# More FFN weight blocks copied to bf16 ahead of use, and other transfers placed anew, in a transformer layer on eight cores

**Profile.** One profiled execution on the slowest core, in us unless ns is written; L12 is line 12 of the kernel. 1 busy time (PEld: TensorE's weight loads), 2 busy tenths in 40 slices (PEclk: granted clock), 3 DMA queues, 4 the chain that ended last, 5 costly groups with the idle time before them and its releaser, 6 DMA issues.

```text
span 2302.1 us, 44185 instructions; the slowest of 8 cores (2277.5 to 2302.1 us)
## 1 busy us (share of the span) xinstructions
PE 2189.2 (95%) x15525; PEld 1396.1 (61%) x15688; DVE 1073.7 (47%) x2189; ACT 693.6 (30%) x1342; POOL 361.8 (16%) x600
## 2 busy tenths in 40 slices
PE   5899999989999999999999899999999999999997
PEld 4566664556646565566544448678677686775443
DVE  5677765666666766665653131121211212211467
ACT  3444552345515553345411101121211212211000
POOL 1111110112102221122112101102111021011321
PEclk8999999999999999999999899999999999999999
DMA  7999979799879779697885789799999899997997
GB/s 129 183 182 198 172 149 217 210 218 224 201 183 234 203 170 191 216 248 189 156 290 186 178 268 191 169 203 213 231 210 225 172 195 206 212 205 189 315 286 279
DMA packets 118766, 477.60 MB, mean 207 GB/s; under 512 B 14223, under 2 KB 14239, under 8 KB 107335
## 3 DMA queue, kind: packets, MB, share of 16 engines
q0 software_dynamic: 84848, 307.93, 66.7%
q1 hardware_dynamic: 33696, 166.74, 20.8%
HBM read 530.65 MB, written 158.86 MB: 300 GB/s over the span
## 4 chain that ended last, share of the span: by engine, by line
PE 76%; DMA 12%; DVE 6%; issue 4%; ACT 1%; POOL 1%; DVEq 0%; SPq 0%; ACTq 0%; POOLq 0%
PE ps L762 15%; PE ps L805 15%; PE ps L473 10%; PE ps L773 9%; PE ps L486 8%; PE ps L447 7%; PE ps L458 6%; DVE FW L1157 2%; DMA wr<-wb 2%; DMA wv<-wv_t 2%; DMA xp<-x_own 1%; DMA xs<-zero,zidx 1%; DMA xst<-xs 1%; PE ps L698 1%; DMA xb<-x_own 1%
## 5 line engine op out<-in xcount | busy, mean ns | idle before, releaser
L473 PE MATMUL ps<-wv,xT 128*128 128x256 bf16 x2048 | 242.8, 278 | 22.9 <-DMA wv<-wvb 9.1
L805 PE MATMUL ps<-wr,gb 128*128 128x512 bf16 x1124 | 249.4, 381 | 8.5 <-DMA wr<-wb 4.6
L762 PE MATMUL ps<-xg,wr 128*128 128x256 bf16 x2048 | 246.1, 274 | 4.8 <-ACT eos L1117 4.8
L1097 ACT ACTIVATE sil<-ps 128x256 bf16<-128x256 f32 (+2 forms) x160 | 74.7, 470 | 573.5 <-PE ps L762 487.6
L773 PE MATMUL ps<-xg,wr 128*128 128x0 bf16 x2048 | 245.0, 273 | 0.0
L458 PE MATMUL ps<-xT,wq 128*128 128x512 bf16 x978 | 231.9, 379 | 7.5 <-DVE qt L1222 3.7
L1511 DVE TENSOR_TENSOR gb<-sil,ps 128x256 bf16<-128x256 bf16 (+1 forms) x128 | 62.4, 488 | 368.8 <-PE ps L762 284.8
L473 PEld LDWEIGHTS ps<-wv,xT 128*128 128x128 bf16 x2048 | 200.6, 100 | 52.5 <-issue 26.0
L486 PE MATMUL ps<-wo,ob 128*128 128x512 bf16 x996 | 224.3, 379 | 6.9 <-DVE y L1362 3.1
L447 PE MATMUL ps<-xT,wk 128*128 128x512 bf16 x983 | 223.2, 379 | 3.2 <-DMA wk<-wkb 0.7
L762 PEld LDWEIGHTS ps<-xg,wr 128*128 128x128 bf16 x2048 | 200.6, 98 | 30.1 <-issue 5.1
(11 more groups left out here) (187 smaller groups left out, 2630.1 us busy)
## 6 DMA issues: line engine op xcount, KB each, us to landing
wr<-w_t POOLq DMA_DIRECT2D x176, 512.0 KB, 27.2
wr<-wb POOLq DMA_DIRECT2D x64, 512.0 KB, 17.3
wb<-w_t POOLq DMA_DIRECT2D x48, 512.0 KB
wv<-wvb POOLq DMA_DIRECT2D x42, 512.0 KB
wk<-wkb POOLq DMA_DIRECT2D x40, 512.0 KB
wq<-wqb POOLq DMA_DIRECT2D x40, 512.0 KB, 7.8
y1d<-y SPq DMA_DIRECT2D x20, 1024.0 KB, 8.0
xst<-xs SPq DMA_DIRECT2D x40, 512.0 KB, 20.5
```

The source lines that it names most:

```text
L473: ins = t.matmul(self.ps[:, b, (i % 2) * 256:(i % 2 + 1) * 256], self.x_of(q)[:, k, i * 128:(i + 1) * 128], self.wv[:, k * 256:(k + 1) * 2 ...
L762: ins = t.matmul(self.ps[:, bk, 0:w], self.wr[c % NRING][:, k * 128:(k + 1) * 128], rhs, start=(k == 0), stop=(k == 15))
L805: ins = t.matmul(self.ps[:, bk, :], lhs, self.wr[c % NRING][:, dg * 512:(dg + 1) * 512], start=(ic == 0), stop=(ic == 7))
L1097: a.activation(self.sil[n % 2][:, 0:w], self.ps[:, self.bank[0, b, ic, s], 0:w], AF.Silu).then_inc(self.a_sil, 1)
```

**Starting point.**

- time, median of 3 runs (range): 2305.18 us (2300.76 to 2307.29)
- profiled execution's own time: 2303.72 us
- its span on the slowest core; on all cores: 2302.1 us; 2277.5 to 2302.1 us
- TensorE matmul busy: 2189.2 us (95%)
- VectorE, ScalarE, GpSimd busy: 1073.7, 693.6, 361.8 us
- loads of ring buffers from fp32, of 512 KB each: 176, median 27.2 us from issue to landing
- loads of ring buffers from the bf16 copies: 64, median 17.3 us
- copies to bf16: 48
- loads of `xst`, 512 KB each: 40, median 20.5 us

**Computes.**

```python
x = x + attention(layernorm(x))    # q, f, v projections, chunked GLA, rmsnorm, Wo
xf = layernorm(x)
weights, idx = top_k(softmax(xf @ gate_w.T), 2)
h = einsum('td,eid->eti', xf, w1)
g = silu(h) * einsum('td,eid->eti', xf, w3)
eo = einsum('eti,edi->etd', g, w2)
y = einsum('etd,te->td', eo, comb)               # comb: the two weights of each token
z = silu(xf @ ws1.T) * (xf @ ws3.T) @ ws2.T      # shared expert
x = x + y + z
```

**Modification.** The list of copied blocks grows from 48 to 62: two blocks fewer of the shared expert (14 of its 24), six blocks of each expert in place of four. Of these, 56 are copied in attention: 15, 23 and 18 in passes 2, 3 and 4 (before 10, 20 and 18). Six follow in the first shared block, ahead of its ring loads 18 to 23, with a semaphore of their own. The fifth tile of each expert is now fetched by an indirect DMA of GpSimd's queue that leaves out rows past the expert's count; its buffer is zeroed once. The transposes for the first expert move from before the first shared output tile to before the fourth. Five accumulator loads move from the output part of expert 2 to the ends of experts 1 to 5. The stores of `y1` are split into four.

```diff
-CASTS = [(8, _j) for _j in range(8, 24)] + [(_e, _j) for _e in range(NX) for _j in (5, 11, 17, 23)]
+CASTS = [(8, _j) for _j in range(10, 24)] + [(_e, _j) for _e in range(NX) for _j in (3, 7, 11, 15, 19, 23)]
-CAST_AT = {_g: 5 if _g in (48, 64) else 1 for _g in range(48, 78)}
-CAST_AT.update({_g: 3 if _g == 32 else 1 for _g in range(32, 47, 2)})
+EARLY = 56
+CAST_AT = {_g: 5 if _g in (48, 64) else 2 if _g in (52, 56, 60, 68) else 1
+           for _g in range(32, 77) if _g != 47}
...
-            if b < NX:
+            if 0 < b < NX:
                 self.pe_xg(t, b)
             for tt in range(4 if 0 < b < NB - 1 else 8):
+                if b == 0 and tt == 3:
+                    self.pe_xg(t, 0)
                 self.pe_down(t, b, tt)
...
+        v.tensor_tensor(self.zo[:, :], self.zq[:, :], self.ze[:, :], OP.add)
+        self.dve_then(v, v.tensor_tensor(self.zg[:, :], self.zq[:, :], self.zc[:, :], OP.is_ge))
+        self.dve_then(v, v.scalar_tensor_tensor(self.row5[:, :], self.zg[:, :], FAR, self.zo[:, :], OP.mult, OP.add))
...
+                    v.memset(self.xst[4][:, :], 0.0)
...
+    def pool_row5(self, p, e):
+        if e:
+            p.wait_ge(self.t_xg, 5 * e)
+        else:
+            p.wait_ge(self.d_zero[1], 16)
+            for i in range(3):
+                p.wait_ge(self.d_sc[i], 32 * len(range(i, 16, 3)))
+        p.indirect_dma_start(self.xst[4][:, :], None, self.xs[:, :],
+                             bass.IndirectOffsetOnAxis(self.row5[:, e:e + 1].bitcast(U32), 0),
+                             bounds_check=self.limit, oob_is_err=False).then_inc(self.d_xst[4], 16)
...
-            p.wait_ge(self.d_cast, 16 * len(CASTS))
+            if n < EARLY:
+                p.wait_ge(self.d_cast, 16 * EARLY)
+            else:
+                p.wait_ge(self.d_cast_late, 16 * (len(CASTS) - EARLY))
...
+            if 18 <= c < 24:
+                self.pool_cast(p, ncast)
+                ncast += 1
             if c == 25:
                 self.pool_empty(p)
+                self.pool_row5(p, 0)
+            if c % 24 == 22 and 0 < c // 24 < NX:
+                self.pool_row5(p, c // 24)
...
     def sp_y1(self, s, n):
-        s.wait_ge(self.v_y1, 4 * (n + 1))
-        s.dma_start(self.y1d[n * 128:(n + 1) * 128, :], self.y1[n % 2][:, :]).then_inc(self.d_y1[n % 2], 16)
+        for dg in range(4):
+            sl = slice(dg * 512, (dg + 1) * 512)
+            s.wait_ge(self.v_y1, 4 * n + dg + 1)
+            s.dma_start(self.y1d[n * 128:(n + 1) * 128, sl], self.y1[n % 2][:, sl]).then_inc(self.d_y1[n % 2], 16)
...
-        for j in range(5):
+        for j in range(4):
             self.sp_xst(s, 0, j)
...
-                if e == 2:
-                    self.sp_acc(s, 8 + tt)
+                if 1 <= e <= 5 and tt == 4:
+                    self.sp_acc(s, 7 + e)
```

More of the change, by code:

```diff
@@ L229, in __init__ @@
         self.zidx = at("zidx", [128, 16], I32, o + 5728)
+        self.zq = at("zq", [128, NX], F32, o + 5792)
+        self.zg = at("zg", [128, NX], F32, o + 5824)
+        self.row5 = at("row5", [128, NX], I32, o + 5856)
         self.rows = at("rows", [128, 8], I32, o + 5376)
@@ L294, in __init__ @@
         self.d_cast = sem("d_cast")
+        self.d_cast_late = sem("d_cast_late")
         self.p_iota = sem("p_iota")
@@ L1321, in dve_empty @@
     def dve_empty(self, v):
-        v.wait_ge(self.p_iota, 6)
+        v.wait_ge(self.p_iota, 7)
         self.dve_then(v, v.tensor_scalar(self.zc[:, :], self.cnt[:, :], float(CAP), None, OP.min))
@@ L1500, in dve_mix, with dve_xg @@
                                OP.add).then_inc(self.v_mix, 1)
+    def dve_xg(self, v, e):
+        for j in range(5):
+            n = 5 * e + j
+            v.wait_ge(self.t_xg, n + 1)
+            v.tensor_copy(self.xg[e % 2][:, 8:16, j * 128:(j + 1) * 128],
+                          self.pbf(self.bank["xg", n, 1]).rearrange("p (k t) -> p k t", t=128)
+                          ).then_inc(self.v_xg, 1)
     def dve_ffn(self, v):
@@ L1527, in dve_ffn @@
                         self.dve_mix(v, T)
-            if b < NX:
-                for j in range(5):
[L1530 to L1534, removed]
+            if 0 < b < NX:
+                self.dve_xg(v, b)
             if b == 0:
                 for tt in range(nt):
+                    if tt == 3:
+                        self.dve_xg(v, 0)
                     y = self.acc[ABUF[tt]]
@@ L1677, in pool_cast @@
     def pool_cast(self, p, n):
-        p.dma_start(self.wb[n, :, 0:D], self.ffn_weight(*CASTS[n])).then_inc(self.d_cast, 16)
+        p.dma_start(self.wb[n, :, 0:D], self.ffn_weight(*CASTS[n])).then_inc(
+            self.d_cast if n < EARLY else self.d_cast_late, 16)
     def pool_chunk(self, p, c):
@@ L1728, in pool_program @@
         self.pool_wk(p, 1)
-        for tile, step, mult in ((self.zp, 0, 5), (self.zb, 128, 1), (self.zw, -16, 1), (self.ze, CAP, 0)):
-            p.iota(tile[:, :], [[step, NX]], base=0, channel_multiplier=mult,
+        for tile, step, base, mult in ((self.zp, 0, 0, 5), (self.zb, 128, 0, 1), (self.zw, -16, 0, 1),
+                                       (self.ze, CAP, 0, 0), (self.zq, 0, 512, 1)):
+            p.iota(tile[:, :], [[step, NX]], base=base, channel_multiplier=mult,
                    allow_small_or_imprecise_dtypes=True).then_inc(self.p_iota, 1)
@@ L1810, in sp_x @@
         if n >= 2:
-            s.wait_ge(self.d_y1[n % 2], 16 * (n // 2))
+            s.wait_ge(self.d_y1[n % 2], 64 * (n // 2))
             s.wait_ge(self.v_xn2, n - 1)
@@ L1829, in sp_acc @@
         elif b < 2:
-            s.wait_ge(self.d_y1[b], 16 * 8)
+            s.wait_ge(self.d_y1[b], 64 * 8)
             s.wait_ge(self.v_xn2, 15 + b)
@@ L1945, in sp_program @@
                 self.sp_acc(s, a + 5)
-            if a < 5:
+            if a < 4:
                 self.sp_xst(s, 1, a)
```

**Outcome.** Slower: a run takes 0.92% more time than it did.

The kernel became slower: 2322.84 us (median of 5, 2316.64 to 2335.45) after 2305.18 us (median of 5 on the same chip, 2300.76 to 2307.36). The ratio is 1.0092, with a 95% interval of 1.007 to 1.0113, or +18 us.

The account below looks back on a forecast made before the run. The prediction took TensorE to bound the kernel, its idle time being many short waits. Its terms, 9 + 9 - 3 = 15 us won, gave 2290 us, 8 times in 10 between 2273 and 2303 us.

Parts of the forecast that it names:

- the charge for the added copies: Attention passes 2 and 3: eight more copies, some 20 us of transfers, charged as a 3 us loss.
- The 9.1 us that TensorE already waited for the v weights: Attention passes 2 and 3: TensorE's existing 9.1 us loss to v weights, cited beside the added copies.
- The way to the other side: Copies queued ahead of attention weights and empty-row zeroing lengthen waits beyond the FFN's gain: about 2314 us; slower given 0.10.
- the 9 us for the later transposes: First shared block: three output tiles of other work cover the first expert's transposes' wait for gathered rows; about 9 us won.
- The other 9 us: FFN, full DMA engines: most of 4.6 us (ring weights), 4.8 us (eviction buffer) and half the clock's 3.6 us go.

**Why the prediction was wrong.**

Forecast was 2290 us, 0.7% less; measured was 2322.84 us, 0.9% more.

**The main cause is pass 2 of attention, which makes 15 copies in place of 10 and grew from 266.9 to 290.8 us.** Those five copies alone, put into the kernel before, gave a ratio of 1.0074 (2314.90 us, against a median of 2296.27 us for the kernel before on that chip; pass 2 at 289.6 us). The changed kernel with pass 2's ten copies of before gave 0.9953 (2287.22 us, pass 2 at 264.2 us). Between the two output projections of pass 2 the DMA engines were busy for 0.93 of the time before the change and 0.99 after it. The copies stand in one queue with the reloads of the attention weights, and TensorE waited for these: its idle time in that stretch rose from 10.4 to 22.2 us on core 0, with 14.6 us of waits for the v weights in place of 5.0. The mean granted clock fell from 0.98 to 0.96, and the same matmuls were busy 5 to 7 us longer (7.2 us by the kernel before, where some records are missing, and 4.8 us by the kernel with pass 2's ten copies). Of pass 2's copies 14 stand between the projections in place of 7, since two old ones moved there as well; the runs don't part their share from that of the five new ones. Nor do they part the order in the queue from the load on the engines.

**The step that failed** is the charge for the added copies: eight more copies in passes 2 and 3 were put at "some 20 us of transfers", and of these 3 us were charged. Pass 2 alone grew by 23.9 us for five of them; the other three, in pass 3, cost 0.5 us. The charge was wrong twice. First, a copy was priced by the 512 KB that it writes, 2.4 us at 215 GB/s; each of the five cost pass 2 4.8 us (23.9 / 5) and kept the 16 engines busy for an estimated 6 us (some 29 us for five, from the shares of busy time over the pass). Second, the transfers were taken to lie beside TensorE's work, and in pass 2 they came onto the path. The prediction read the DMA share of a full stretch in the FFN and priced relief there by it, and names no share for the passes that were to take the copies. The trace before has it: 0.93 for pass 2, against 0.77 and 0.82 in stretches of passes 3 and 4. The 9.1 us that TensorE already waited for the v weights was placed in passes 2 and 3 and read as a small item; it is the sum over the whole span, and 5.0 us of it stand in pass 2 on core 0.

**The way to the other side** was named, with 2314 us, and slower was given a chance of 0.10. Its first half, copies ahead of the attention weights, is what happened. Its second, a late zeroing of the empty rows, did not show: the first shared block took 174.1 us, 7.1 us less than before.

**The FFN's gain came in full on the core that was read, and in part at the median.** Of the 9 us for the later transposes, 7.1 us came at the median of the cores and 9.6 us (183.7 to 174.1) on the core that the prediction read; with the transposes moved alone the block took the same 174.1 us. The other 9 us, for the weights, the eviction buffer and the clock, came out as 13.3 us on that core (743.9 to 730.6 in the experts) and 4.6 us at the median.

**The experts' gain had two remedies, and either brought most of it.** With the list of copies of before and all other moves kept, the kernel took 0.9948 of before, and the experts 730.7 us on the core read; some cores kept up to 9 us of waits. With only five more copies in the kernel before, and none of the other moves, the experts took 736.7 us on that core. In the mean of the eight cores, in one profiled execution of each kernel on three chips, they took 737.5 us before, 731.2 us with those five copies alone, 732.0 us with the other moves alone and 729.2 us with both. The prediction named both and did not part them. The fetch of only the occupied rows and the spread of the accumulator loads weren't tried apart from one another.

**A smaller part of the loss is open.** Behind pass 2 the changed kernel's attention is 6.7 us longer than with all copies as before (stages of 262.7, 230.8 and 74.1 us against 262.3, 228.0 and 70.6). Three more copies in pass 3 and other slots in pass 4 are what differs there; which of them it is was not tried. It is not the store of `y1`: with that store in one piece the stages took 262.4, 230.0 and 72.9 us.

The Trainium skill, "DMA: Bandwidth & Descriptors", section "Queues, rings and completion order", says that each DMA engine goes round the queues that have work, one packet at a time. The trace fits it: with 15 copies in pass 2 in place of 10, on core 0, the median landing of the v weights, in the copies' own queue, was 14.8 us in place of 8.1, while that of the stores in SyncE's queue rose less, from 9.1 to 10.6 us (`wkb`) and from 6.9 to 9.6 us (`wqb`).

**What to carry to other kernels.**

Work that is moved to "idle" transfer time has to be priced in the stage that takes it: read the DMA share there, not over the span. In this kernel five copies put where the share was 0.93 lengthened the pass by 23.9 us, and three put where it was 0.77 by 0.5 us. Ahead of a wait for a transfer, look at what else stands in the same queue. When a change has several parts, a gain in one stage says little about which of them earned it: here further copies and the moves beside them shortened the same waits, the moves alone brought the half per cent, and the copies on top of them brought no further gain in the total that shows.

**What the runs showed of the hardware.**

A copy of a 1 MB fp32 block to 512 KB of bf16, both in DRAM, cost pass 2 about 4.8 us (23.9 us for five) where the DMA share was 0.93, and about 2 us in passes 3 and 4, where a share of 0.86 to 0.89 rose to 0.93 to 0.95; three copies cost pass 3 0.5 us in all where 0.77 rose to 0.89. So part of the cost came before the share reached 1.

Waits of 1 to 4 us, spread over the pass, came with more than their length: in pass 2, 11.8 us of added idle time came with 5 to 7 us of longer matmuls. On core 0 the granted clock fell to the lower of its two levels three times between the projections (0.57 in the mean of 472 to 480 us, 0.53 from 534 to 541 us, 0.50 from 592 to 595 us), each time within 3 us of waits for the v weights, and stayed at the upper level behind other waits of the same length.
